# A graph layer on one core: scaling moved to the eviction, Y placed into its homes, six slots for A

### Which function is being tuned?

```python
# x: (8, 2048, 128) f32, adj: (2048, 2048) f32, weight: (128, 128, 7) f32
h = maximum(layernorm(x, axis=-1), 0)          # no gain, no offset, eps 1e-5
# chebyshev(adj, h, 3): adj@h, adj@adj@h, adj@adj@adj@h; both adjacencies are adj
parts = [h, *chebyshev(adj, h, 3), *chebyshev(adj, h, 3)]
y = einsum('bnik,iok->bno', stack(parts, 3), weight)
out = x + y
```

### What does the change do?

VectorE's normalisation goes. GpSimd subtracts the mean in place (`centre`), the transposed, centred values pass ReLU and the split unscaled, and the factor 1/std is applied when the projection is evicted. VectorE evicts the first of the four batches (`place_terms`), ScalarE three (`keep_terms`), each in two instructions: two terms into `y_out`, and U and the term of the first hop straight into their homes, but for one quadrant whose place is taken (`next_apart`), which is still stored and loaded. The weights are put in another order on the host for that. `y_out` has four buffers, which with `y_next` and two of the four `x_in` lie in `a_raw`, now of six slots; so only one panel of A is loaded before the projection has gone through. PSUM of the projection has six banks in turn instead of four. A second panel of a sum gives up its slot when the sum is made, not when it is split. The standard deviation is taken for two units at once. Eight right sides are prepared between units 13 and 27, every second one, not from 18 to 25. Y is stored from GpSimd's queue and x loaded from SyncE's, as before.

```diff
+EARLY = {13 + 2 * k: k for k in range(QB)}
-RAW = 5
+RAW = 6
+XIN = 4
+YOUT = 4
+STATS = 8
...
+            slot = (k + 4) % RAW if k < first else (k - first) % (RAW - 1)
...
-        x_norm = u_blocks[:, HOME[1][1, 0], 6:8, :]
-        x_in = u_blocks[:, HOME[1][0, 0], 6:8, :]
-        y_out = u_blocks[:, HOME[1][1, 1], :, :].rearrange("p (v k) w -> p v (k w)", v=2)
+        x_res = a_raw[:, RAW - 1, :].rearrange("p (v w) -> p v w", v=2)
+        x_in = [x_res[:, 0, :], x_res[:, 1, :], x_more[:, :], r_sum[:, 1, :]]
+        y_out = [a_raw[:, v, :] for v in range(YOUT)]
+        y_next = a_raw[:, YOUT, :].rearrange("p (v w) -> p v w", v=2)
...
-        ps_proj = [pb(f"ps_proj{b}", [P, TERMS * C]) for b in range(HB)]
-        ps_hop = [pb(f"ps_hop{i}", [P, W]) for i in range(2)] + ps_turn
+        ps_proj = pb("ps_proj", [P, 6, TERMS * C])
+        ps_hop = ps_turn + [ps_proj[:, 2, :], ps_proj[:, 3, :]]
...
+        def next_apart(u):
+            return place_of(u)[0] == (0, 1)
+        def both_homes(u, b):
+            q, blk = place_of(u)
+            a, z = HOME[0][q], HOME[1][q]
+            return u_blocks[:, a:z + 1:z - a, blk, b * C:(b + 1) * C]
...
             def load_x(u):
-                if u >= 2:
-                    sp.wait_ge(norm_ready, u - 1)
-                sp.dma_start(x_in[:, u % 2, :], x[u, :, :]).then_inc(x_landed[u % 2], 16)
+                if u >= XIN:
+                    sp.wait_ge(turned, u - XIN + 1)
+                sp.dma_start(x_in[u % XIN], x[u, :, :]).then_inc(x_landed[u % XIN], 16)
+            def wait_raw_free(k):
...
+                user, i, older = RAW_HELD[k]
+                if i:
+                    sp.wait_ge(a_summed, l_sums_before(user) + 1)
+                    return
+                sp.wait_ge(a_ready, user + 1)
+                if loads(user) == 2:
+                    sp.wait_ge(sum_kept[slot], 16 * kept_before(user + 1, slot))
...
-            for t in range(3):
-                load_a(t)
-            for u in range(2, UNITS):
-                load_x(u)
-            for half in range(2):
-                load_y(0, (1, 0), half)
-                load_y(0, (0, 0), half)
-            for half in range(2):
-                load_y(0, (1, 1), half)
+            for u in range(UNITS):
+                if u + XIN + 1 < UNITS:
+                    load_x(u + XIN + 1)
+                if u == NB + QB + 4:
+                    load_a(0)
+            load_a(1)
+            load_a(2)
...
-            def store_unit(u):
...
-                pool.dma_start(u_blocks[:, HOME[0][q, c], blk, :], y_out[:, u % 2, 3 * W:4 * W]
-                               ).then_inc(u_moved[u % 2], 16)
-                pool.dma_start(spill[:, c, q, :, blk * W:(blk + 1) * W].rearrange("k p w -> p k w"),
-                               y_out[:, u % 2, 0:3 * W].rearrange("p (k w) -> p k w", k=3)
-                               ).then_inc(y_stored[u % 2], 16)
+            def store_terms(u):
+                q, blk = place_of(u)
+                pool.wait_ge(kept, (HB - 1) * (u + 1))
+                pool.wait_ge(placed, u + 1)
+                pool.dma_start(spill[0:2, q[1], q[0], :, blk * W:(blk + 1) * W].rearrange("k p w -> p k w"),
+                             y_out[u % YOUT].rearrange("p (k w) -> p k w", k=2)
+                             ).then_inc(y_stored[u % YOUT], 16)
+                if next_apart(u):
+                    pool.dma_start(spill[2, q[1], q[0], :, blk * W:(blk + 1) * W], y_next[:, blk % 2, :]
+                                 ).then_inc(next_stored[blk % 2], 16)
+            def centre(u):
+                pool.wait_ge(stats_ready, u + 1)
+                by_batch = x_in[u % XIN].rearrange("p (b c) -> p b c", b=HB)
+                mean = mean_var[:, u % STATS, :, 0:1].broadcast_to((P, HB, C))
+                nc.gpsimd.tensor_tensor(by_batch, by_batch, mean, ALU.subtract).then_inc(centred, 1)
...
+            centre(0)
+            centre(1)
             for u in range(UNITS):
-                if 18 <= u < 18 + QB:
-                    sum_right(u - 18)
-                store_unit(u)
+                if u + 2 < UNITS:
+                    centre(u + 2)
+                if u in EARLY:
+                    sum_right(EARLY[u])
+                store_terms(u)
...
             def project(u):
                 pe.wait_ge(ht_ready, u + 1)
                 for b in range(HB):
...
+                    m = HB * u + b
+                    if m >= 6:
+                        older, ob = divmod(m - 6, HB)
+                        if ob:
+                            pe.wait_ge(kept, (HB - 1) * older + ob)
+                        else:
+                            pe.wait_ge(placed, older + 1)
+                    bank = ps_proj[:, m % 6, :]
...
             def keep_terms(u):
...
+                for b in range(1, HB):
+                    scale = rstd[:, u % STATS, b:b + 1]
+                    bank = ps_proj[:, (HB * u + b) % 6, :].rearrange("p (k c) -> p k c", k=TERMS)
                     act.wait_ge(projected, HB * u + b + 1)
-                    nc.scalar.activation(by_term[:, :, b], ps_proj[b][:].rearrange("p (k c) -> p k c", k=TERMS),
-                                         ACT.Copy).then_inc(y_ready, 1)
+                    nc.scalar.activation(by_term[:, :, b], bank[:, 0:2], ACT.Copy, scale=scale)
+                    if next_apart(u):
...
+                    else:
+                        last = nc.scalar.activation(both_homes(u, b), bank[:, 2:4], ACT.Copy, scale=scale)
+                    last.then_inc(kept, 1)
...
-            def normalise(u):
...
+            def place_terms(u):
...
+                nc.vector.tensor_scalar_mul(by_term[:, :, 0], bank[:, 0:2], scale)
...
+                else:
+                    last = nc.vector.tensor_scalar_mul(both_homes(u, 0), bank[:, 2:4], scale)
+                last.then_inc(placed, 1)
...
             for u in range(UNITS):
                 if u + 1 < UNITS:
                     turned_lo(u + 1)
-                if u + 2 < UNITS:
-                    normalise(u + 2)
+                if u % 2 == 0:
+                    inverse_std(u)
+                place_terms(u)
                 if u + 3 < UNITS:
-                    batch_stats(u + 3)
-                    mean_and_var(u + 3)
+                    stats(u + 3)
```

More of the change, by code:

```diff
@@ L71, in raw_before, with raw_slots @@
     return sum(loads(i) for i in range(t))
+def raw_slots():
+    slots, held, last = [], [], {}
+    for t in range(STEPS):
+        for i in range(loads(t)):
+            k = len(slots)
+            first = raw_before(NP * QB)
+            slot = (k + 4) % RAW if k < first else (k - first) % (RAW - 1)
+            held.append(last.get(slot))
+            slots.append(slot)
+            last[slot] = (t, i, k)
+    return slots, held
+RAW_SLOT, RAW_HELD = raw_slots()
+RAW_COUNT = [RAW_SLOT[:k + 1].count(RAW_SLOT[k]) for k in range(len(RAW_SLOT))]
 def l_sums_before(t):
@@ L78, in kept_before @@
 def kept_before(t, slot):
-    return sum(loads(i) == 2 and raw_before(i) % RAW == slot for i in range(t))
+    return sum(loads(i) == 2 and RAW_SLOT[raw_before(i)] == slot for i in range(t))
 PAIRED = [r for r, p in enumerate(PRODUCTS) if len(p[0]) == 2]
@@ L87, in r_sums_before, with r_sum_slot, r_sum_older @@
     return sum(len(PRODUCTS[i // QB % NP][2]) == 2 for i in range(k))
+def r_sum_slot(j):
+    return 0 if j < QB else j % 2
+def r_sum_older(j):
+    if j <= QB:
+        return j - 1
+    return j - 2 if j > QB + 1 else -1
 def prepared_at(t):
@@ L185, in build @@
         projected = sem("projected")
-        y_ready = sem("y_ready")
-        y_stored = sems("y_stored")
-        u_moved = sems("u_moved")
+        kept = sem("kept")
+        placed = sem("placed")
+        y_stored = sems("y_stored", YOUT)
+        next_stored = sems("next_stored")
         a_landed = sems("a_landed", RAW)
@@ L210, in unit_of, with place_of, y_loads @@
             return NB * q[1] + QB * q[0] + blk
+        def place_of(u):
+            c, nb = divmod(u, NB)
+            return (nb // QB, c), nb % QB
+        def next_apart(u):
[4 more added lines that the diff above has]
+            return u_blocks[:, a:z + 1:z - a, blk, b * C:(b + 1) * C]
         def raw_slot(t, i):
-            return (raw_before(t) + i) % RAW
+            return RAW_SLOT[raw_before(t) + i]
         def raw_landings(t, i):
-            return 16 * ((raw_before(t) + i) // RAW + 1)
+            return 16 * RAW_COUNT[raw_before(t) + i]
+        def y_loads(hop, q):
+            return hop + (q == (0, 1))
         def wait_step(eng, t):
@@ L231, in wait_u @@
                 unit = max(unit_of(q, blk) for q in used)
-                eng.wait_ge(u_moved[unit % 2], 16 * (unit // 2 + 1))
+                eng.wait_ge(kept, (HB - 1) * (unit + 1))
+                eng.wait_ge(placed, unit + 1)
             else:
@@ L242, in right_side @@
             if summed_pair(k):
-                return r_sum[:, r_sums_before(k) % 2, :]
```

(142 more changed lines are left out.)

49 lines of the change are left out of this document (20 added, 29 removed).

### What does the profiler show before the change?

How to read it: one execution, slowest core, us unless ns; L and a number is a source line. 1 busy time by engine, 2 the same in 40 slices (tenths; PEclk the granted TensorE clock), 3 DMA queues, 4 the chain that set the end, 5 groups by cost and what they waited for, 6 DMA issues and landing times.

```text
span 1109.7 us, 12442 instructions
## 1 busy us (share of the span) xinstructions
PE 1046.1 (94%) x4544; PEld 853.0 (77%) x4544; DVE 641.3 (58%) x1074; ACT 360.3 (32%) x531; POOL 365.8 (33%) x263
## 2 busy tenths in 40 slices
PE   5887769998999799999999999999999999999998
PEld 4665548876877688878888888888888888888887
DVE  6778824667563656545555545565475555555542
ACT  5665642222222222332222223323322222233221
POOL 1334420177763553451023200354550232403110
PEclk9999889998999899999999999999999999999999
DMA  6887785577678754793233342274553433634431
GB/s 236 307 326 261 261 338 221 180 268 285 220 298 290 259 189 172 264 333 143 96 100 101 117 157 95 78 261 175 216 198 98 149 132 115 227 107 149 143 124 67
DMA packets 62414, 215.20 MB, mean 194 GB/s; under 512 B 6928, under 2 KB 6928, under 8 KB 59280
## 3 DMA queue, kind: packets, MB, share of 16 engines
q1 hardware_dynamic: 42768, 151.47, 39.5%
q0 software_dynamic: 9216, 33.56, 7.9%
q10 hardware_dynamic: 10368, 29.36, 6.8%
HBM read 151.45 MB, written 54.53 MB: 186 GB/s over the span
## 4 chain that ended last, share of the span: by engine, by line
PE 70%; DMA 15%; POOL 5%; ACT 4%; DVE 4%; issue 2%; POOLq 0%; ACTq 0%; DVEq 0%; SPq 0%
PE ps_turn L436 12%; PE ps_turn L437 12%; PE ps_turn L438 12%; PE ps_hop L436 11%; PE ps_hop L437 11%; PE ps_hop L438 11%; DMA a_sums<-a_raw 6%; DMA a_raw<-panels 5%; DMA y_spill<-u_blocks 4%; POOL a_raw L357 3%; ACT u_blocks L473 3%; DVE a_lo L579 2%; DVE u_blocks L566 1%; POOL r_sum L370 1%; ACT a_hi L483 1%
## 5 line engine op out<-in xcount | busy, mean ns | idle before, releaser
L579 DVE TENSOR_TENSOR a_lo<-a_raw,a_hi 128x1024 fp32r<-128x1024 f32 x168 | 227.2, 1353 | 286.0 <-ACT a_hi L483 286.0
L483 ACT ACTIVATE a_hi<-a_raw 128x1024 fp32r<-128x1024 f32 x168 | 178.2, 1061 | 656.3 <-PE ps_turn L438 274.5
L370 POOL TENSOR_TENSOR r_sum<-u_blocks 128x512 f32<-128x512 f32 x120 | 175.2, 1469 | 420.7 <-DVE r_ring L584 420.6
L436 PE MATMUL ps_hop<-r_ring,a_hi 128*128 128x512 f32 x672 | 264.5, 394 | 9.0 <-DVE a_lo L579 9.0
L436 PE MATMUL ps_turn<-r_ring,a_hi 128*128 128x512 f32 x672 | 263.7, 392 | 8.8 <-DVE a_lo L579 8.8
L437 PE MATMUL ps_hop<-r_ring,a_hi 128*128 128x512 f32 x672 | 263.7, 392 | 0.0
L438 PE MATMUL ps_hop<-r_ring,a_lo 128*128 128x512 f32 x672 | 263.4, 392 | 0.0
L437 PE MATMUL ps_turn<-r_ring,a_hi 128*128 128x512 f32 x672 | 263.2, 392 | 0.0
L438 PE MATMUL ps_turn<-r_ring,a_lo 128*128 128x512 f32 x672 | 263.0, 391 | 0.0
L436 PEld LDWEIGHTS ps_hop<-r_ring,a_hi 128*128 128x128 f32 x672 | 127.5, 190 | 37.7 <-issue 5.7
L436 PEld LDWEIGHTS ps_turn<-r_ring,a_hi 128*128 128x128 f32 x672 | 127.2, 189 | 37.2 <-issue 8.7
(11 more groups left out here) (31 smaller groups left out, 524.6 us busy)
## 6 DMA issues: line engine op xcount, KB each, us to landing
a_raw<-panels SPq DMA_DIRECT2D x128, 512.0 KB, 4.7
a_raw<-a_sums SPq DMA_DIRECT2D x80, 512.0 KB, 3.3
y_spill<-u_blocks POOLq DMA_DIRECT2D x32, 768.0 KB, 4.9
u_blocks<-y_spill SPq DMA_DIRECT2D x24, 1024.0 KB, 7.3
a_sums<-a_raw ACTq DMA_DIRECT2D x40, 512.0 KB, 4.1
u_blocks<-x_units SPq DMA_DIRECT2D x32, 256.0 KB, 3.1
u_blocks<-u_blocks POOLq DMA_DIRECT2D x32, 256.0 KB, 3.2
x_res<-x_units SPq DMA_DIRECT2D x32, 256.0 KB, 3.7
```

The source lines that it names most:

```text
L370: nc.gpsimd.tensor_tensor(r_sum[:, j % 2, :], home(n // NP, used[0], blk), home(n // NP, used[1], blk), ALU.add if sign > 0 else ALU.subtr ...
L436: nc.tensor.matmul(bank[:], hi, u_lo, start=jb == 0, stop=False)
L483: nc.scalar.activation(a_hi[:, t % 2, :], a_raw[:, raw_slot(t, 0), :], ACT.Copy).then_inc(a_hi_ready, 1)
L579: nc.vector.tensor_tensor(a_lo[:, t % 2, :], a_raw[:, raw_slot(t, 0), :], a_hi[:, t % 2, :].bitcast(F32), ALU.subtract).then_inc(a_ready, 1)
```

### How long did it take before?

| | |
|---|---|
| time, median of 3 runs | 1103.79 us (1100.9 to 1109.33) |
| the profiled execution: its own time, its span | 1111.51 us, 1109.7 us |
| granted TensorE clock in it, mean | 0.982 |
| PE, DVE, ACT, POOL busy | 1046.1, 641.3, 360.3, 365.8 us |
| DMA moved | 215.20 MB, 194 GB/s over the span |
| chain that ended last: PE, DMA, POOL, ACT, DVE | 70%, 15%, 5%, 4%, 4% |

### What was predicted before the run?

The prediction took the projection's waits and the first hop's slot stalls to be what the change could shorten: 1103.8 - 27 (projection) - 12 (first hop) = 1065 us, 8 times in 10 between 1040 and 1086.

### Faster or slower?

The edit saved 4.3% of the run time.

The kernel after takes 1056.96 us (median of 4 runs, 1056.6 to 1057.77), the one before 1103.51 us beside it: 0.9572 of it, with a 95% interval of 0.9534 to 0.9611, or 46.5 us less. The profiled execution took 1057.12 us, its span is 1055.3 us. DMA moved 194.22 MB instead of 215.20.

A forecast was written before the change was run, and what follows sets the result against it.

The forecast's parts named there:

- The projection, predicted at 27 us: First 161 us, 32 units normalised and projected: 0.86 us less a unit, 27 us gained, all on the path.
- the two waits that the prediction named: First stage: ScalarE's eviction waits 16.0 us for stores of Y; VectorE's normalisation takes 1.4 us a unit.
- 3.8 forecast: Projection: time per unit after the change, waits included, 3.8 us against about 4.66 us before.
- GpSimd as the link: Projection: GpSimd's centring, about 1.4 us a unit between store issues, becomes what every transpose waits for.
- the slower case: Projection at 5.3 us a unit, first hop as before: 1125 us; chance of slower by over 1% 0.03.
- The first hop, predicted at 12 us: First hop: a sixth slot, earlier release of the second panel and 6 MB fewer Y loads return 12 us.
- some 24 us of stalls: First hop up to 400 us: some 24 us lost as panels wait for slots that storing the sums holds.
- From 400 us on: Hops from 400 us on: nothing changes.

### Why was the prediction right?

It said 1065 us, 1040 to 1086; measured were 1057. Two things made the kernel faster, and the larger lies ahead of the hops: the projection of the 32 units ends 28.0 us earlier (the first hop matmul at 136.8 us instead of 164.8), and the first hop, which used to stall, brings about 18.5 us more.

*The projection, predicted at 27 us, measured 28.0.* The size was right, and the two waits that the prediction named were on the path: a unit fell on the average from 4.66 to 3.78 us (the time from the first projection to the end of the last, over 32), against 3.8 forecast. Two causes are shown, each by what it costs when it is put back. Taking the normalisation off VectorE is the first: with the subtraction of the mean put back on VectorE alone, the hops began 14.6 us later and the kernel took 14.2 us more (1071.2 us). The second is ScalarE's wait for the stores of Y, which held the eviction for 16.0 us before and is gone after. Here the prediction gave the four buffers as the remedy and named the smaller transfers beside them; the runs showed either to be enough. Two buffers with the reduced transfers cost next to nothing (1057.2 us, hops at 138.1 us), four buffers with the old transfers cost the projection as little (hops at 137.7 us), and only two buffers with the old transfers bring the wait back (15.8 us) and start the hops 13.0 us later. That 14.6 and 13.0 make 27.6 does not make them the two halves of the 28.0 us. From the store of unit 0 to that of unit 13 the kernel before took 54.7 us and the one after 44.3, a gain of 10.4; with VectorE's work back it is 50.7, with the stores' wait back 52.0. So 6.4 and 7.7 us come back for a gain of 10.4: the two held nearly the same pace side by side (4.04 and about 4.1 us a unit before), and either cure without the other, the rest as after, would bring the smaller part of the 10.4 us (4.0 or 2.7).

What the prediction left out is a third link, the eight right sides that GpSimd sums during the projection. Before, units 18 to 25 took 5.5 us each, as the sum, the eviction, the store and the next sum followed one another; after, units 13 to 28 take 4.57 us each, against 3.41 ahead of them, with these sums in the chain. So 3.78 us is the mean of two paces, and that it met the forecast 3.8 so closely is in part luck. The order of the right sides, the split eviction and the six banks were not undone by themselves; their shares of the 28.0 us stay open.

*GpSimd as the link.* The way to a slower kernel was that GpSimd, between store issues, would become what each transpose waits for. It did become that for some units: ahead of the right sides the chain goes at one unit in four over a store issue (0.73 us) and the centring (1.06 us) to the transposes, and for the rest over ScalarE's evictions and TensorE's matmuls. The pace there is 3.41 us a unit, not the 5.3 us that the slower case needed. The centring took 1.06 to 1.16 us where the prediction had 1.4, and VectorE was hardly held up: its statistics took 278 ns an instruction after and 277 before. Nearest to the slower case come the units with a right side, whose sum (1.29 us) GpSimd makes as well: two units take about 9 us there. The Trainium skill says, in "Perfetto Trace Analysis", section "Optimizing Scalar/DVE Operations", that moving work between GpSimd and VectorE might not help since they share an SBUF port; here it gave 14.2 us, in a stage where few of VectorE's instructions (8 of 339 between 17 and 130 us) read two operands from SBUF.

*The first hop, predicted at 12 us, came to about 18.5: the term that was too small.* The prediction counted some 24 us of stalls and let half of them return, without a reason for the half. Nearly all that could return did: TensorE runs the first hop at full pace (175 and 179 matmuls in 40 us, 150 and 136 before). The mechanism was the named one, panels waiting for slots that hold sums until they are stored. With five slots and the late release put back, and nothing else, the kernel took 1075.6 us, 18.7 us more; the slots alone, put into the kernel before, took 16.4 us off it (1088.0 against 1104.4 us). The 6 MB fewer loads of Y, which the prediction named beside the slots, are not needed for it: the kernel before with the slots alone still loads them, and its first hop no longer stalls (177 matmuls in a stretch that had 150). The wait itself is a ring, seen in the trace of the kernel before: a store of a sum (5.3 us), the load of a slot (3.6 us) and the next sum (2.9 us) follow one another. A sixth slot and the earlier release together took it away as a whole; which of the two does more, and whether one would have brought a half, was not tried. Of the 24 us, which were read from a profiled execution 8.0 us above the median of its kernel, not all were there to be gained: that execution passed 924 matmuls from 165 to 400 us at a granted clock of 0.95, while the kernel after with the slots of before passed 961 at 1.00, and the kernel after 1034. So 73 of the 110 missing matmuls, or 16.6 us at 0.227 us each, are the slots'; the rest goes with the lower clock of that execution, though the loads of Y differ too.

*From 400 us on* nothing changed, as said: 2649 against 2641 matmuls in 600 us.

### What carries over to other kernels?

A wait for buffers has two cures, more buffers or a transfer that lands sooner, and where a change brings both, each looks worthless when it is undone alone; undo both before calling either idle. Two costs that are measured one at a time need not add up to the gain, even if their sum fits: look at them stretch by stretch, since two links of like pace hide each other. A stall on a ring of slots need not come back by a share: here one more slot and a release at the last real reader, together, returned all of it. Before off-loading to GpSimd, look at whether VectorE's own instructions in that stage lengthen beside it, which the mean time of one tells; here they did not, and it paid.

### What did the runs show of the hardware?

VectorE's instructions lengthen beside GpSimd only in some forms. In the kernel after, the groups of VectorE from 200 to 400 us, where GpSimd sums panels and right sides:

```profile
L702 DVE TENSOR_TENSOR a_lo<-a_raw,a_hi 128x1024 fp32r<-128x1024 f32 x37 | 70.0, 1893 | 31.1 <-ACT a_hi L597 30.9
...
L727 DVE TENSOR_TENSOR u_blocks<-u_blocks,ps_proj 128x512 f32<-128x512 f32 x34 | 21.8, 677 | 5.7 <-PE ps_proj L538 5.7
```

and from 440 to 1000 us:

```profile
L702 DVE TENSOR_TENSOR a_lo<-a_raw,a_hi 128x1024 fp32r<-128x1024 f32 x103 | 130.8, 1270 | 151.4 <-ACT a_hi L597 151.4
...
L727 DVE TENSOR_TENSOR u_blocks<-u_blocks,ps_proj 128x512 f32<-128x512 f32 x90 | 58.2, 682 | 40.0 <-PE ps_proj L538 40.0
```

The split of a panel reads two operands from SBUF and goes from 1270 to 1893 ns; the gathering reads one from SBUF and one from PSUM and stays (682 and 677 ns). Taken one by one from 200 to 1000 us, the 100 splits that no instruction of GpSimd overlapped took 1.21 to 1.23 us each; the 48 that one overlapped took 1.88 us on the mean, up to 3.46, while the gatherings took 0.67 to 0.69 us either way. The Trainium skill, "SBUF — State Buffer", section "SBUF: two separate sides", says that an instruction of VectorE with two SBUF inputs and one of GpSimd that reads SBUF lock each other out of a shared port; the trace agrees, as far as VectorE's side goes. VectorE was busy 36.7 of 40 us in one stretch of the first hop and still not on the path, since TensorE found its panels ready (busy 39.6 us).

A store of the same 512 KB landed in 3.5 us at 218 GB/s of total traffic and in 5.1 us at 304 GB/s. Between two runs with the same compute and two buffers, that decided whether the two were enough.
